# High and low weights in one pass of 512 columns, in the output products of a chain of attention and dense layers

### What does this kernel compute?

```python
# L0, two wide cross-attentions: H, K = 16 heads of 128
h = _layer_norm(x, ln1_scale, ln1_offset)
x = res + _cross_attention(h, xf_1, ...)      # ends in: ctx @ wo + bo, (2048 -> 256)
...
x = res + _cross_attention(h, xf_2, ...)
h = _layer_norm(x, ln_mlp_scale, ln_mlp_offset)
h = jax.nn.gelu(h @ w_fc1 + b_fc1, approximate=False) @ w_fc2 + b_fc2   # 256 -> 1024 -> 256
return x + h
# L1 (grouped attention), L2 (channel attention), L3 (two attentions), then
mlp_out = gelu(ln_out @ w1 + b1) @ w2 + b2    # 256 -> 1024 -> 256
return x + mlp_out
```

### What does the change do?

The high and low weights of a ring slot now lie in one tensor, side by side. In the output product of a wide pair and in the second product of a dense layer, one pass of 512 columns multiplies the high part of the activations with high and low weights at once: the lower half of the bank collects high x high, the upper half high x low. The pass of the low part with the high weights goes to the lower half as before. At the end VectorE adds the lower half to x, waits for that, and adds the upper half.

```diff
--- before.py
+++ after.py
@@ -129,7 +129,8 @@
         self.row = sb("row", [P, ROW_WIDTH])
         self.ident = sb("ident", [P, P])
         self.raw = [sb(f"raw{i}", [P, PARTS, PART]) for i in range(RAW)]
-        self.w = [(sb(f"w_hi{i}", [P, PARTS, PART], F32R), sb(f"w_lo{i}", [P, PARTS, PART], F32R)) for i in range(RING)]
+        self.w_both = [sb(f"w_both{i}", [P, 2, PARTS, PART], F32R) for i in range(RING)]
+        self.w = [(both[:, 0], both[:, 1]) for both in self.w_both]
         self.stats, self.moments = sb("stats", [P, 9, NT, 6]), sb("moments", [P, 9, NT, 2])
         self.spread, self.rstd = sb("spread", [P, 9, NT]), sb("rstd", [P, 9, NT])
         self.minus_half = sb("minus_half", [P, 1])
@@ -154,7 +155,7 @@
         self.rows_done, self.turned, self.h_hi_done, self.whole_done, self.h_lo_done = (
             sem(s) for s in ("rows_done", "turned", "h_hi_done", "whole_done", "h_lo_done"))
         self.tile_done = sem("tile_done")
-        self.x_biased, self.x_done = sem("x_biased"), sem("x_done")
+        self.x_biased, self.x_done, self.half_added = sem("x_biased"), sem("x_done"), sem("half_added")
 
     def sb(self, name, shape, dtype=F32):
         return self.stack.enter_context(self.nc.sbuf_tensor(name, shape, dtype))
@@ -257,6 +258,10 @@
 
 
 
+def both_parts(core, w, i, pattern, **sizes):
+    return core.w_both[w % RING][:, :, i, :].rearrange(pattern, **sizes)
+
+
 def step(n, t=0):
 
     if n in (L1_OUT, L2_X):
@@ -473,6 +478,17 @@
 def add_tile_to_x(core, dve, n, t, made_in):
     dve.wait_ge(core.x_biased, n + 1)
     dve.tensor_tensor(core.x[:, t, :], bank(core, made_in)[:, 0:D], core.x[:, t, :], ALU.add).then_inc(core.x_done, 1)
+
+
+def add_halves_to_x(core, dve, n, t, made_in):
+
+    dve.wait_ge(core.x_biased, n + 1)
+    dve.tensor_tensor(core.x[:, t, :], bank(core, made_in)[:, 0:D], core.x[:, t, :], ALU.add).then_inc(core.half_added, 1)
+    dve.wait_ge(core.half_added, NT * (HALVED[n]) + t + 1)
+    dve.tensor_tensor(core.x[:, t, :], bank(core, made_in)[:, D:2 * D], core.x[:, t, :], ALU.add).then_inc(core.x_done, 1)
+
+
+HALVED = {0: 0, 1: 1, 2: 2, 6: 3}
 
 
 def start_up(core):
@@ -759,15 +775,16 @@
         if boundary(s) and s > 0:
             pe.wait_ge(core.x_done, NT * (s // PAIRS))
         wo = part(core, s, 3, "p (h n) -> p h n", h=HP)
+        wo_both = both_parts(core, s, 3, "p a (h n) -> p a h n", h=HP)
         first, final = s % PAIRS == 0, s % PAIRS == PAIRS - 1
         for t in range(NT):
             made = bank(core, BANKS_O0[t])[:, 0:D]
+            whole_bank = bank(core, BANKS_O0[t]).rearrange("p (a n) -> p a n", a=2)
             high, low = (x[:, :, t * P:(t + 1) * P] for x in c[s % 2])
             for h in range(HP):
                 if t == 0:
                     pe.wait_ge(c_hi_done, HP * s + h + 1)
-                pe.matmul(made, high[:, h, :], wo[0][:, h, :], start=first and h == 0, stop=False)
-                pe.matmul(made, high[:, h, :], wo[1][:, h, :], start=False, stop=False)
+                pe.matmul(whole_bank, high[:, h, :], wo_both[:, :, h, :], start=first and h == 0, stop=False)
             for h in range(HP):
                 if t == 0:
                     pe.wait_ge(c_lo_done, HP * s + h + 1)
@@ -1023,7 +1040,7 @@
     def add_tile(dve, a, t):
 
         dve.wait_ge(o_made if t == NT - 1 else first_o_made, PAIRS * (a + 1))
-        add_tile_to_x(core, dve, a, t, BANKS_O0[t])
+        add_halves_to_x(core, dve, a, t, BANKS_O0[t])
 
     def measure_added(dve, a, t):
 
@@ -1136,11 +1153,13 @@
         def fc2(g):
             await_part(core, pe, block + 1, g)
             pe.wait_ge(low_done, n * PAIRED + g + 1)
-            w2 = part(core, block + 1, g, "p (f n) -> p f n", f=2)
+            w2 = both_parts(core, block + 1, g, "p a (f n) -> p a f n", f=2)
             for t in range(NT):
+                whole_bank = bank(core, OUT_BANKS[t]).rearrange("p (a n) -> p a n", a=2)
+                high, low = (x[:, :, t * P:(t + 1) * P] for x in parts[g % 2])
                 for f in range(2):
-                    last = product(pe, bank(core, OUT_BANKS[t])[:, 0:D], [x[:, f, t * P:(t + 1) * P] for x in parts[g % 2]],
-                                   [x[:, f, :] for x in w2], start=g == 0 and f == 0, stop=g == PAIRED - 1 and f == 1)
+                    pe.matmul(whole_bank, high[:, f, :], w2[:, :, f, :], start=g == 0 and f == 0, stop=False)
+                    last = pe.matmul(whole_bank[:, 0], low[:, f, :], w2[:, 0, f, :], start=False, stop=g == PAIRED - 1 and f == 1)
                 if g == PAIRED - 1 and t == 0:
                     last.then_inc(first_made, 1)
             last.then_inc(fc2_made, 1)
@@ -1178,9 +1197,9 @@
     def add(dve, n, add_at):
 
         dve.wait_ge(first_made, n + 1)
-        add_tile_to_x(core, dve, add_at, 0, OUT_BANKS[0])
+        add_halves_to_x(core, dve, add_at, 0, OUT_BANKS[0])
         dve.wait_ge(fc2_made, PAIRED * (n + 1))
-        add_tile_to_x(core, dve, add_at, 1, OUT_BANKS[1])
+        add_halves_to_x(core, dve, add_at, 1, OUT_BANKS[1])
     for n, block in enumerate((MLP0_BLOCK, MLP1_BLOCK)):
         core.freed[block], core.freed[block + 1] = (hidden_made, PAIRED * (n + 1)), (fc2_made, PAIRED * (n + 1))
     return dict(tensor=tensor, scalar=scalar, vector=vector, add=add, low_done=low_done)
```

### Where does the old version spend its time?

The page is one execution under the profiler, slowest core; times in us unless marked ns, Lnnn a source line. Parts: engine busy times, 40 slices in busy tenths (PEclk is TensorE's granted clock), DMA queues, the critical chain, the costliest instruction groups (busy, mean ns, idle before and its releaser), DMA issues.

```text
span 261.4 us, 5683 instructions; the slowest of 8 cores (257.6 to 261.4 us)
## 1 busy us (share of the span) xinstructions
PE 242.1 (93%) x2182; PEld 216.8 (83%) x2182; DVE 155.6 (60%) x369; ACT 146.5 (56%) x321; POOL 157.2 (60%) x153
## 2 busy tenths in 40 slices
PE   7898999999999988999999998999998879888995
PEld 7578989999998888999998897789566768666894
DVE  3497546456556557546656855793776754655652
ACT  2277756756765565765666533475266582475350
POOL 2186979797775797777768416674110783399312
PEclk9999999999999999999999999999999989999999
DMA  6976499777626079343444013000310000400001
GB/s 98 238 290 204 115 302 259 252 267 243 201 61 233 3 232 331 88 169 153 160 160 163 0 16 147 0 4 1 100 63 0 3 0 3 160 3 0 4 0 40
DMA packets 8095, 31.16 MB, mean 119 GB/s; under 512 B 898, under 2 KB 1542, under 8 KB 5382
## 3 DMA queue, kind: packets, MB, share of 16 engines
q1 hardware_dynamic: 8064, 30.81, 37.5%
q10 hardware_dynamic: 6, 0.00, 0.0%
HBM read 30.55 MB, written 0.26 MB: 118 GB/s over the span
## 4 chain that ended last, share of the span: by engine, by line
PE 64%; DVE 10%; POOL 7%; DMA 6%; issue 5%; ACT 5%; SPq 1%; DVEq 0%; POOLq 0%; ACTq 0%
PE ps L110 8%; PE ps L111 8%; PE ps L112 8%; DMA raw<-in_weights 6%; PE ps L753 5%; PE ps L354 3%; PE ps L732 3%; POOL w_lo L237 3%; PE ps L1307 3%; PE ps L774 2%; PE ps L769 2%; PE ps L770 2%; POOL score L2014 2%; PE ps L1885 2%; PE ps L1298 2%
## 5 line engine op out<-in xcount | busy, mean ns | idle before, releaser
L237 POOL TENSOR_TENSOR w_lo<-raw,w_hi 128x512 fp32r<-128x512 f32 x77 | 98.7, 1300 | 39.4 <-ACT w_hi L231 22.8
L231 ACT ACTIVATE w_hi<-raw 128x512 fp32r<-128x512 f32 x77 | 45.4, 628 | 4.8 <-DMA raw<-in_weights 4.2
L296 POOL TENSOR_TENSOR rstd<-spread,minus_half 128x1 f32<-128x1 f32 x14 | 7.8, 558 | 34.4 <-DVE spread L276 34.4
L1015 DVE TENSOR_TENSOR v<-ps,value_shift 128x512 f32<-128x512 f32 x16 | 11.0, 690 | 26.4 <-PE ps L112 26.4
L110 PE MATMUL ps<-h_hi,w_hi 128*128 128x256 f32 x80 | 22.9, 287 | 0.0
L860 ACT ACTIVATE q<-ps,cols 128x256 f32<-128x256 f32 x32 | 13.4, 470 | 16.7 <-PE ps L112 14.8
L112 PE MATMUL ps<-h_hi,w_lo 128*128 128x256 f32 x80 | 22.5, 281 | 0.0
L111 PE MATMUL ps<-h_lo,w_hi 128*128 128x256 f32 x80 | 22.4, 280 | 0.0
L354 PE MATMUL ps<-ident 128*128 128x128 f32 x134 | 19.8, 289 | 0.4 <-ACT values L1830 0.4
L354 PEld LDWEIGHTS ps<-ident 128*128 128x128 f32 x134 | 17.3, 197 | 1.6 <-issue 0.7
L110 PE MATMUL ps<-ctx_hi,w_hi 128*128 128x256 f32 x60 | 17.3, 289 | 1.4 <-POOL w_lo L237 1.3
(11 more groups left out here) (198 smaller groups left out, 681.5 us busy)
## 6 DMA issues: line engine op xcount, KB each, us to landing
raw<-in_weights SPq DMA_DIRECT2D x21, 1024.0 KB, 6.5
values_raw<-in_value_rows SPq DMA_DIRECT2D x14, 256.0 KB, 7.9
raw<-in_weights SPq DMA_DIRECT2D x8, 256.0 KB, 9.4
row<-in_row SPq DMA_DIRECT2D x1, 512.0 KB, 10.6
row<-in_row SPq DMA_DIRECT2D x1, 384.0 KB, 11.3
row<-in_row SPq DMA_DIRECT2D x1, 288.0 KB, 7.8
ctx_cols<-in_ctx_cols SPq DMA_DIRECT2D x1, 256.0 KB, 3.0
x<-in_x_rows SPq DMA_DIRECT2D x1, 256.0 KB, 7.0
```

Source lines behind the costliest of these rows:

```text
L231: act.activation(core.w[w % RING][0][:, i, :], core.raw[w % RAW][:, i, :], ACT.Copy).then_inc(core.w_hi_done, 1)
L237: engine.tensor_tensor(lo[:, i, :], core.raw[w % RAW][:, i, :], hi[:, i, :].bitcast(F32), ALU.subtract).then_inc(core.apart_done.get((w, i ...
L1015: dve.tensor_tensor(v[s % 2][:], bank(core, BANK_V).rearrange("p (b n) -> p b n", b=HB), shift, ALU.add).then_inc(v_done, 1)
```

### How fast was the old version?

| | us |
|---|---|
| median of 3 runs | 263.69 (262.03 to 265.11) |
| profiled execution, its own time | 263.37 |
| its span on the slowest core, from the first to the last instruction | 261.4 |
| spans of the 8 cores | 257.6 to 261.4 |

### What was expected?

The prediction took TensorE to bound the kernel where the change acts. It summed 3.4 us of added VectorE adds less 1.2 us saved on TensorE: 263.69 + 2.2 = 265.9 us, between 263.4 and 267.8 us.

### What happened to the run time?

New time over old: 1.0118, so slower.

The changed kernel takes 266.79 us (median of 4 runs, 266.60 to 266.95) against 263.05 us for the kernel before beside it (4 runs, 262.03 to 265.11): a ratio of 1.0118, 95% interval 1.007 to 1.0166. It is slower, by 1.2%. The profiled execution took 266.74 us; its slowest core spans 264.8 us, the cores lie between 261.0 and 264.8 us, and the median of a die's cores went from 259.1 and 258.7 to 262.1 and 262.2 us.

What follows compares the result with a forecast made beforehand.

Steps and rivals of the forecast that it cites:

- Main cause: Where outputs go into x: two dependent VectorE adds a tile instead of one, at four places, 3.4 us added.
- The boundary between the wide layers: Adds to x between the two wide layers: 0.7 us added, as TensorE has other pairs' products to fill in.
- At the end the prediction took 0.9 us: Kernel end: only the store follows the last add; the two tiles' dependent adds cost 0.9 us.
- The saving on TensorE: Wide outputs and dense layers: 96 fewer passes at 0.013 us of instruction cost each save 1.2 us.
- The prediction's rival: Weight loading sets the 0.12 us pass; merging saves 5.8 us, ending at 261.3 us; faster by over 1%: 0.08.
- second term: TensorE's 1.2 us saved by merging 96 passes, set against the 3.4 us of adds.

Runs made afterwards that it cites:

- the second profile of the changed kernel: The changed kernel run again with no edit, against the kernel before on the same chip: 267.92 us, ratio 1.0138.

### Why was the prediction right, and where its sum was not?

**Main cause: right.** The kernel became slower because VectorE adds two halves to x in sequence where it added one accumulator, at four places where everything behind waits for x. The steps in the traces are 0.92, 0.92, 0.92 and 0.76 us, together 3.5 us. With the upper half's add taken out and the merged passes kept, all four vanish: the kernel takes 262.49 us, against 263.10 us for the kernel before and 267.92 us with both adds, all on the same chip. The mean span over all cores and runs, which scatters less than the slowest of eight, was 258.75, 259.48 and 262.45 us; it is called the mean core below. The forecast was 3.4 us of adds less 1.2 us saved, a time of 265.9 us and a range of 263.4 to 267.8 us; 266.79 us lies in it. The slowdown of 1.2% falls where the prediction saw a chance of 0.37 (slower by over 1%), and not where it saw 0.55 (within 1%).

**The boundary between the wide layers: mis-sized.** The prediction took 0.7 us there, since TensorE has other pairs' products to fill in. It measured 0.92 us and none of it came back: from the first layer's first add to the next layer's first output product the median core takes 17.08 us before and 18.00 us after. TensorE did fill in, and waited only about 0.7 us longer for the two tiles' rows (0.65 and 0.30 us, where it had waited 0 and 0.26 us). But the work that it filled in had to be done anyway, and the next layer's products still began only when the rows were there. At the end the prediction took 0.9 us, and 0.76 us were measured.

**The saving on TensorE: the failed step.** The prediction put 0.013 us of each pass down to the instruction, from 0.12 us a pass less 0.107 us for 256 columns at one a cycle, and so a saving of 96 x 0.013 = 1.2 us. The passes show much less: the next start comes 0.234 us behind 512 columns and 0.118 to 0.119 us behind 256, so the time goes nearly by columns, at 0.46 ns each, at the full granted clock of 2.4 GHz. The prediction's rival, by which loading the weights sets the 0.12 us and a 512-column pass costs well under two, falls with that too. A pair's output, with four passes fewer, went from 1.51 to 1.48 us in the second wide layer and from 1.49 to 1.48 us in the first, which is 0.003 to 0.009 us a pass; a dense group's product went from 1.38 to 1.39 us. Little of this reached the time: three pairs of the first layer gained nothing (22.70 us in both), and on cores without the stall told below the stretch from the first wide layer's first add to x to the second's went from 63.97 us to 63.83 us with merged passes and one add, 0.14 us.

The Trainium skill, "TensorE: Matmul & The Clock Gate", in its section "Wait — 56ns, not 53.3ns?", says that back-to-back matmuls start N / 2.4 GHz plus about 2.5 ns apart at the full clock. By that the change would save 96 x 2.5 ns = 0.24 us, an estimate; the traces agree with so small a fixed cost, but not with the rate per column, which is 0.46 ns here and not 0.42.

**What the sum left out, first: a stall that the merging mostly avoids.** At 95 to 101 us, in the second wide layer, one VectorE multiply meets a GpSimd add. The timelines of the two engines, first of the kernel before (core 6), where VectorE's multiply took 1.59 us:

```profile
98.29 1.59 DVE L999 TENSOR_TENSOR weight<-expd,inverse 128x256 f32<-128x256 f32 x1
...
98.31 1.29 POOL L469 TENSOR_TENSOR x<-x,row 128x512 f32<-128x512 f32 x1
```

then of the kernel after (core 0), where it took 0.42 us and GpSimd's add was the longer one:

```profile
98.66 0.42 DVE L1016 TENSOR_TENSOR weight<-expd,inverse 128x256 f32<-128x256 f32 x1
...
98.71 1.53 POOL L474 TENSOR_TENSOR x<-x,row 128x512 f32<-128x512 f32 x1
```

Starting 0.02 us ahead VectorE is held up, starting 0.05 us ahead it holds GpSimd up. The slow outcome costs that pair of heads 0.91 us (9.16 against 8.25 us from one value operation to the next). It struck 11 of 16 cores with passes of 256 columns and 2 of 24 with merged ones. VectorE's lead had a median of 0.03 us with passes of 256 columns and of 0.05 us with merged ones; no slow case has a lead over 0.035 us, and no fast one a lead under 0.031 us. That the merged passes move the meeting is what the counts show; that it would hold in another build is not shown.

The Trainium skill, "SBUF — State Buffer", section "Who interferes with whom", says that a VectorE instruction with two SBUF inputs contends with a GpSimd instruction that reads SBUF, and that the order of issue decides who waits. Both multiplies here have two SBUF inputs, and the 1.59 against 0.42 us agree; by the starts in the trace VectorE was 0.02 us ahead in the slow case too, so at that distance the starts do not show which came first at the memory.

The stall explains most of what merging gave. With one add the mean core ended 259.48 - 258.75 = 0.73 us earlier than before the change: 0.14 us are the second layer's passes, and 0.91 x (11/16 - 2/24) = 0.55 us the rarer stall, an estimate from the profiled cores. With both adds in place and the same products sent as passes of 256 columns, the mean core ended 3.93 us behind that of the kernel before on its chip, and with merged passes 2.97 us behind on the other: about 1 us for the merging there, in which the stall and the falls of the clock told next are mixed.

**Second: the clock.** Behind the second wide layer TensorE now waits 1.83 us for the first rows, where it waited 0.91 us. On some cores the granted clock then fell to half, 1.2 GHz. The windows of core 4 after the change (stretch; length; busy us and instructions of TensorE's passes, its weight loads, VectorE, ScalarE and GpSimd; mean granted clock as a share of 2.4 GHz; DMA share and GB/s):

```profile
143.50:145.50 2.00, 0.44 (x4) 0.25 (x3) 1.86 (x7) 0.00 (x0) 0.54 (x1) 1.00 0.16 66
145.50:147.50 2.00, 1.61 (x12) 1.46 (x13) 1.68 (x7) 0.46 (x1) 0.55 (x1) 0.90 0.00 0
147.50:149.50 2.00, 2.00 (x11) 2.00 (x10) 1.71 (x5) 1.57 (x2) 0.28 (x1) 0.50 0.00 0
149.50:151.50 2.00, 2.00 (x15) 2.00 (x14) 1.60 (x6) 0.17 (x1) 1.80 (x4) 0.75 0.03 8
```

From the first rows to the low part of the first dense layer's split these cores took 7.32 to 7.58 us instead of 6.40, about 1.1 us more. The fall befell 5 of 24 cores with two adds and 0 of 16 with one. Two adds against one then make 3.5 us of steps and 1.1 x 5/24 = 0.23 us on average from the clock, 3.7 us; the mean spans differ by 262.45 - 258.75 = 3.70 us. The share of the clock was not isolated by a run of its own, and that the longer wait causes the fall is inferred from where it happens and in which kernels.

The clock also fell in a later block, whose products the change leaves as they were, at 210 to 223 us. There a fall cost 1.2 to 1.4 us, and a longer one 2.6 to 2.7 us: on 3 of 8 cores before, on 1 of 16 changed, on 1 of 8 with one add and on 3 of 8 with 256-column passes and two adds. Why it differs is open. The measured time is that of the slowest of eight cores, and such a fall adds to it in full on that core. In the first profile of the changed kernel the slowest core had the stall and the fall behind the second wide layer; in the profile before it had the stall and the later fall; in the second profile of the changed kernel it had the later fall, of the longer kind. Two sets of runs of the same changed kernel have medians 1.1 us apart (266.79 and 267.92 us).

**The balance, and the luck in it.** For the mean core: 3.5 us of adds, 0.2 us of clock, 0.7 us saved by merging, 3.0 us in all (262.45 - 259.48 = 2.97 us). The prediction had 3.4 us of adds and 1.2 us saved, 2.2 us in all. Its adds stand on a mechanism that the runs confirm. That merging saved the mean core anything near its second term is luck: the saving came for the most part from a stall that the prediction did not have, and not from the passes. It had no term for the clock, nor for the slowest core losing more than the mean one: the medians of the first runs differ by 266.79 - 263.05 = 3.74 us.

### What carries over to other kernels?

Before merging passes, read from starts what one costs at two sizes: if the time goes by columns, as it did here (0.234 us for 512, 0.118 us for 256), fewer and longer passes save next to nothing on the engine, and whatever they need in return has to be paid from elsewhere. A partial sum kept apart has to be brought together somewhere; at a normalisation boundary each dependent add stood in full on the path, 0.46 us for each of two tiles, and four such places cost 3.5 us. And where the time is that of the slowest of several cores, compare the mean core as well: it showed the 0.7 us that merging gave, which the slowest core's scatter hid.

### What did the runs show of the hardware that was not expected?

A TensorE pass of reduced-precision float operands takes 0.46 ns a column at the full granted clock, for 256 columns (0.118 us) as for 512 (0.234 us), while weight loads of 0.19 us each run beside the passes. Two adds to the same tile, the second waiting for the first, start 0.46 us apart, two independent ones 0.34 us, each of 0.42 us: VectorE overlaps the end of one with the start of the next, and a wait between them gives that up. And a difference of 0.03 us in when two engines meet (VectorE 0.02 or 0.05 us ahead) decided over 0.91 us.
